# First layer norm unrolled four stages deep, with the tables and the zeroing of a graph kernel rearranged around it

## The edit

The edge tables are no longer made ahead of the layer norm: the arithmetic that splits the edge columns goes to GpSimd, the copies of those columns out of PSUM to ScalarE, and the step tables (`TABLES`) are put between the layer norm's steps on VectorE, their small products between the transposes. The reads of `d_seq`, `d_next` and the biases go behind those of x, each weight slab between two tiles of x. The tiles `xn` and `xin` now lie inside `adj`. `adj` is zeroed by GpSimd in eight pieces, four outside those tiles and four over them once every tile is transposed. The layer norm is four stages deep (lags 0, 1 and 3). The first products start behind the fifth transposed tile instead of the sixth, all but one piece of them lie in `early`, the first copy out of their banks runs inside the layer norm, and the last turn of slab 0 is done in the loop's first round. The diff, cut:

```diff
@@ -187,9 +189,10 @@
         tabc = S("tabc", [1, FAST], I32)
-        L = Region(R_ACC)
+        L = Region(R_A)
         xn = L("xn", [P, 2, D], F32)
         xin = L("xin", [P, AHEAD, D], F32)
+        LN_CELLS = (L.at - R_A) // 4
@@ -368,33 +371,26 @@
             e.memset(ones[:], 1.0).then_inc(s_ones, 1)
...
-        @on("sync")
-        def _(e):
-            e.dma_start(s_rows[:], I["src"].rearrange("(t p n) -> p t n", p=80, n=P)).then_inc(s_small[1], 16)
-            for b, name in ((0, "L0_gnn_b0"), (2, "L0_ffn_rb1")):
-                e.dma_start(bias[:, b, :], I[name].rearrange("(k p) -> p k", p=128),
...
         @on("scalar")
         def _(e):
             e.dma_start(d_rows[:], I["dst"].rearrange("(t p n) -> p t n", p=80, n=P)).then_inc(s_small[0], 16)
-            e.dma_start(d_seq[:], I["dst"].rearrange("(p n) -> p n", p=P)).then_inc(s_seq, 16)
-            e.wait_ge(s_ones, 3)
-            e.dma_start(d_next[0:P - 1, :], I["dst"][1:1 + (P - 1) * NCH].rearrange("(p n) -> p n", p=P - 1)).then_inc(s_seq, 16)
-            e.dma_start(d_next[P - 1:P, 0:NCH - 1], I["dst"][1 + (P - 1) * NCH:E].rearrange("(p n) -> p n", p=1)).then_inc(s_seq, 16)
+            e.dma_start(s_rows[:], I["src"].rearrange("(t p n) -> p t n", p=80, n=P)).then_inc(s_small[1], 16)
             e.wait_ge(s_id, 1)
-            e.activation(adj[:].rearrange("p t n -> p (t n)"), zero[0:P, :].to_broadcast([P, NT * N]), ACT.Copy).then_inc(s_az, 1)
+            e.activation(rstd[0:1, 0, 3:4], zero[0:1, :], ACT.Sqrt)
+            e.wait_ge(s_etp, 1)
+            e.activation(dcol[:], ps[0:P, 0, 0:NCH], ACT.Copy).then_inc(s_cols, 1)
+            e.wait_ge(s_etp, 2)
+            e.activation(scol[:, 0:NCH], ps[0:P, 1, 0:NCH], ACT.Copy).then_inc(s_cols, 1)
...
             e.wait_ge(s_small[0], 16)
             e.tensor_copy(d_rowf[:], d_rows[:]).then_inc(s_ecast, 1)
             e.wait_ge(s_small[1], 16)
             e.tensor_copy(s_rowf[:], s_rows[:]).then_inc(s_ecast, 1)
+            link(e.tensor_copy(col[0:NW, 0:1], edge_i[:]))
+            link(e.tensor_scalar(col[0:NW, 1:2], col[0:NW, 0:1], float(W), None, ALU.add))
+            link(e.memset(col[:, 9:10], 0.0))
+            link(e.memset(col[:, 15:16], -float(SPAN)))
+            link(e.tensor_copy(step_n[:], step_i[:]))
...
+            def rounded(out, in_, d):
+                link(e.tensor_scalar(out, in_, 1.0 / d, 0.5 / d - 0.5, ALU.mult, ALU.add))
+                link(e.tensor_scalar(out, out, ROUND, ROUND, ALU.add, ALU.subtract))
+            own, tile = key[:, 0:NCH], scol[:, 0:NCH]
+            e.wait_ge(s_cols, 2)
+            rounded(own, tile, P)
+            link(e.tensor_scalar(part[:], own, -float(P), None, ALU.mult))
+            link(e.tensor_tensor(tile, tile, part[:], ALU.add))
+            link(e.tensor_scalar(own, own, float(W), None, ALU.mult))
+            link(e.tensor_tensor(own, own, dcol[:], ALU.add))
+            rounded(part[:], dcol[:], W)
+            link(e.tensor_scalar(part[:], part[:], float(SPAN - W), None, ALU.mult))
+            link(e.tensor_tensor(own, own, part[:], ALU.add))
+        def link_on(e):
             n = [0]
             def link(ins):
                 n[0] += 1
                 ins.then_inc(s_tb, 1)
                 e.wait_ge(s_tb, n[0])
-            def rounded(out, in_, d):
...
-            e.wait_ge(s_etp, 1)
-            link(e.tensor_copy(dcol[:], ps[0:P, 0, 0:NCH]))
...
-            e.wait_ge(s_etp, 3)
-            link(e.tensor_copy(scol[:, 0:NCH], ps[0:P, 1, 0:NCH]))
-            rounded(key[:, 0:NCH], scol[:, 0:NCH], P)
...
-            e.wait_ge(s_seq, 48)
-            link(e.tensor_tensor(junk[:], d_seq[:], d_next[:], ALU.is_gt))
-            link(e.tensor_reduce(col[:, 8:9], junk[:], AX.X, ALU.add))
-            e.sem_inc(s_ecast, 1)
...
-            e.tensor_copy(ones_r[:], ones[0:P, :]).then_inc(s_tab, 1)
+            return link
@@ -502,25 +463,86 @@
             turn(0, d_rowf)
-            e.wait_ge(s_tb, 1)
+            turn(1, s_rowf)
+            e.wait_ge(s_cols, 1)
             for bank, row in ((2, 0), (3, P - 1)):
...
             mm.then_inc(s_etp, 1)
-            turn(1, s_rowf)
-            e.wait_ge(s_iota, 9)
-            e.wait_ge(s_ecast, 3)
-            e.matmul(ps[0:NW, 4, 0:1], earlier[:], col[0:NW, 4:5], start=True, stop=True).then_inc(s_etp, 1)
...
+        def tables_between(e, i):
+            if i == 4:
+                e.wait_ge(s_iota, 9)
+                e.wait_ge(s_ecast, 3)
+                e.matmul(ps[0:NW, 2, 480:481], earlier[:], col[0:NW, 4:5], start=True, stop=True).then_inc(s_etp, 1)
...
+            if i == NT:
+                e.wait_ge(s_ecast, 6)
+                e.matmul(ps[0:1, 2, 496:497], ones[0:P, 0:1], col[:, 8:9], start=True, stop=True).then_inc(s_etp, 1)
...
+        def runs_table(e, link):
+            e.wait_ge(s_iota, 14)
+            e.wait_ge(s_etp, 3)
+            link(e.tensor_scalar(junk[0:NW, :], ps[0:NW, 3, 0:NCH], low_, None, ALU.is_lt))
+            link(e.tensor_reduce(c0, junk[0:NW, :], AX.X, ALU.add))
...
+        def falls_table(e, link):
+            e.wait_ge(s_tab, 1)
+            link(e.tensor_reduce(col[:, 8:9], falls[:], AX.X, ALU.max))
+            link(e.tensor_scalar(col[:, 8:9], col[:, 8:9], 0.0, None, ALU.is_gt))
+            e.sem_inc(s_ecast, 1)
...
+        def chunk_table(e, link):
+            link(e.scalar_tensor_tensor(out=junk[0:1, 0:FAST], in0=step_n[0:1, :], scalar=float(G),
+                                        in1=ps[0:1, 2, 256:256 + FAST], op0=ALU.mult, op1=ALU.add))
+            link(e.tensor_scalar(col[0:1, 14:15], ps[0:1, 2, 496:497], 0.0, None, ALU.is_gt))
+            e.sem_inc(s_ecast, 1)
...
+            link(e.tensor_scalar(tabc[:], junk[0:1, 0:FAST], col[0:1, 13:14], float(NCH), ALU.max, ALU.min))
+            e.tensor_copy(ones_r[:], ones[0:P, :]).then_inc(s_tab, 1)
+        TABLES = {1: runs_table, 6: first_table, 8: past_table, 11: falls_table}
@@ -538,18 +561,27 @@
-        @on("scalar")
-        def _(e):
-            slab_high(e, 0, l0_win[0], 16, l0_wok[0])
-            e.wait_ge(s_ecast, 2)
-            slab_high(e, 1, l0_win[1], 16, l0_wok[1])
         @on("gpsimd")
         def _(e):
-            e.wait_ge(s_tab, 1)
-            for u in range(2):
-                rest_slab(e, u, l0_wok[u], 1)
+            rest_slab(e, 0, l0_wok[0], 1)
+            e.wait_ge(s_etp, 2)
+            rest_slab(e, 1, l0_wok[1], 1)
+            e.wait_ge(s_seq, 48)
+            e.tensor_copy(falls[:], d_seq[:]).then_inc(s_falls, 1)
+            e.tensor_copy(part[:], d_next[:]).then_inc(s_falls, 1)
+            e.wait_ge(s_falls, 2)
+            e.tensor_tensor(falls[:], falls[:], part[:], ALU.subtract).then_inc(s_tab, 1)
+            cells = adj_f.rearrange("p t n -> p (t n)")
+            at = [LN_CELLS + i * (NT * N - LN_CELLS) // 4 for i in range(5)]
+            for a, b in zip(at, at[1:]):
+                e.memset(cells[:, a:b], 0.0).then_inc(s_az, 1)
+            e.wait_ge(s_rows_done, 2 * NT)
+            at = [i * LN_CELLS // 4 for i in range(5)]
+            for a, b in zip(at, at[1:]):
+                e.memset(cells[:, a:b], 0.0).then_inc(s_az, 1)
+        s_rows_done = sem("ln0_tp")
@@ -558,34 +590,46 @@
             of = lambda d, i: d[i * P:(i + 1) * P, :]
             x_in = [sem(f"{tag}_in{i}") for i in range(AHEAD)]
             st = sem(f"{tag}_st")
+            inv = sem(f"{tag}_inv")
             sq = sem(f"{tag}_sq")
             xr = sem(f"{tag}_xr")
-            tp = sem(f"{tag}_tp")
+            tp = s_rows_done
             hi = sem(f"{tag}_hi")
             lo = sem(f"{tag}_lo")
+            DEEP = 3
             def along(*stages):
-                for t in range(NT + 2):
+                for t in range(NT + DEEP):
                     for lag, part in stages:
                         if 0 <= t - lag < NT:
                             part(t - lag, (t - lag) % 2)
+                    yield t
             @on("sync")
             def _(e):
-                def load(i, u):
+                def load(i):
                     if i >= AHEAD:
                         e.wait_ge(xr, i - AHEAD + 1)
                     by_rows(e, rows(i), of(src, i), x_in[i % AHEAD])
-                for i in range(AHEAD):
-                    load(i, i % 2)
-                for u, w in enumerate((I["L0_gnn_W_neigh0"], I["L0_gnn_W_self0"])):
-                    e.dma_start(w_raw[:, u, :, :], view(w)[:, :, 0:128]).then_inc(l0_win[u], 16)
                 for i in range(NT):
-                    if i + AHEAD < NT:
-                        load(i + AHEAD, i % 2)
+                    load(i)
+                    if i == 3:
+                        e.dma_start(w_raw[:, 0, :, :], view(I["L0_gnn_W_neigh0"])[:, :, 0:128]).then_inc(l0_win[0], 16)
+                    if i == 6:
+                        e.dma_start(w_raw[:, 1, :, :], view(I["L0_gnn_W_self0"])[:, :, 0:128]).then_inc(l0_win[1], 16)
+                    if i == 7:
```

(192 more changed lines are left out.)

16 lines of the change are left out of this document (4 added, 12 removed).

## The computation

```python
def _layernorm(x, axis=-1, eps=1e-05):
    m = jnp.mean(x, axis=axis, keepdims=True)
    v = jnp.var(x, axis=axis, keepdims=True)
    return (x - m) / jnp.sqrt(v + eps)

# x: (1250, 1024); src, dst: (40000,) int32, dst sorted
def _sage_layer(h, edge_src, edge_dst, deg_inv, W_self, W_neigh, b):
    msg = h[edge_src]
    agg = jax.ops.segment_sum(msg, edge_dst, num_segments=h.shape[0])
    mean = agg * deg_inv[:, None]
    return h @ W_self + mean @ W_neigh + b
...
h = jax.nn.relu(_sage_layer(x, src, dst, deg_inv, W_self0, W_neigh0, b0))
out = _sage_layer(h, src, dst, deg_inv, W_self1, W_neigh1, b1)
```

## Baseline

| what | value |
|---|---|
| median of 3 runs | 1178.7 us (1177.22 to 1178.97) |
| the profiled execution's own time | 1178.53 us |
| its span in the trace | 1176.7 us |
| TensorE busy over the span | 1082.0 us (92%) |
| VectorE, ScalarE, GpSimd busy | 630.8, 446.1, 153.8 us |

### Its profile

One profiled execution on the slowest core, in us unless ns is written; L12 is line 12 of the kernel. 1 busy time (PEld: TensorE's weight loads), 2 busy tenths in 40 slices (PEclk: granted clock), 3 DMA queues, 4 the chain that ended last, 5 costly groups with the idle time before them and its releaser, 6 DMA issues.

```text
span 1176.7 us, 18108 instructions
## 1 busy us (share of the span) xinstructions
PE 1082.0 (92%) x6504; PEld 1025.6 (87%) x6504; DVE 630.8 (54%) x1115; ACT 446.1 (38%) x935; POOL 153.8 (13%) x171
## 2 busy tenths in 40 slices
PE   2699999999989999999999999999995599999984
PEld 1699999999989999999998999999994588898883
DVE  5738888888743353235333432642224467777762
ACT  5644444435311222121222021553332466666651
POOL 2000000000000001000100200014421223343311
PEclk9999999999999999999999999999997699999977
DMA  5402332123126560034003400765560779999973
GB/s 130 138 15 88 102 102 67 58 82 102 67 67 206 167 183 1 1 101 114 6 1 125 118 1 1 215 209 155 171 215 0 291 224 299 279 268 262 247 179 54
DMA packets 73658, 150.45 MB, mean 128 GB/s; under 512 B 12346, under 2 KB 51191, under 8 KB 69073
## 3 DMA queue, kind: packets, MB, share of 16 engines
q1 hardware_dynamic: 61117, 112.34, 30.8%
q0 software_dynamic: 11840, 36.22, 12.3%
q10 hardware_dynamic: 596, 0.48, 0.1%
HBM read 109.97 MB, written 44.53 MB: 131 GB/s over the span
## 4 chain that ended last, share of the span: by engine, by line
PE 76%; DVE 8%; DMA 5%; issue 5%; ACT 4%; DVEq 1%; ACTq 0%; POOL 0%; POOLq 0%; SPq 0%; PEld 0%
PE ps L1384 19%; PE ps L866 13%; PE ps L1456 9%; PE ps L1115 8%; PE ps L1423 7%; PE ps L2012 5%; DMA out<-o_rows,to_i 4%; PE ps L732 3%; PE ps L670 2%; PE ps L2028 2%; DVE w_lo L2094 2%; ACT w_hi L2048 1%; PE ps L654 1%; PE ps L1998 1%; DVE key_hot L725 1%
## 5 line engine op out<-in xcount | busy, mean ns | idle before, releaser
L739 DVE TENSOR_TENSOR adj<-ps,adj 125x250 f32 x212 | 87.8, 414 | 43.5 <-PE ps L732 35.4
L866 PE MATMUL ps<-h_lo,w_hi 128*128 128x418 f32 x336 | 108.5, 371 | 0.0
L1346 POOL TENSOR_TENSOR s_rows<-s_rows,b1t 125x1368 f32<-125x1368 f32 (+3 forms) x9 | 23.5, 2627 | 625.7 <-DMA s_rows<-in_x 625.7
L866 PE MATMUL ps<-h_hi,w_hi 128*128 128x418 f32 x336 | 100.3, 379 | 0.0
L1423 PE MATMUL ps<-z_hi,adj 125*125 125x342 f32 (+1 forms) x300 | 95.1, 322 | 1.6 <-DVE s_rows L1655 1.6
L1423 PE MATMUL ps<-z_lo,adj 125*125 125x342 f32 (+1 forms) x300 | 94.3, 319 | 1.9 <-issue 1.9
L866 PE MATMUL ps<-h_hi,w_lo 128*128 128x418 f32 x336 | 93.5, 359 | 0.0
L2012 PE MATMUL ps<-xt_hi,w_hi 128*128 128x256 f32 (+1 forms) x272 | 82.7, 304 | 10.1 <-DVE w_lo L2094 8.6
L1115 PE MATMUL ps<-adj,y_hi 125*128 125x416 f32 (+1 forms) x240 | 86.7, 361 | 3.4 <-issue 3.4
L2094 DVE TENSOR_TENSOR w_lo<-w_raw,w_hi 128x2048 fp32r<-128x2048 f32 x34 | 76.5, 2289 | 21.3 <-ACT w_hi L2048 19.9
L1115 PE MATMUL ps<-adj,y_lo 125*128 125x416 f32 (+1 forms) x240 | 86.2, 359 | 0.4 <-issue 0.4
(11 more groups left out here) (294 smaller groups left out, 2691.6 us busy)
## 6 DMA issues: line engine op xcount, KB each, us to landing
w_raw<-in_L_ffn_ew SPq DMA_DIRECT2D x34, 1024.0 KB
xin<-in_x SPq DMA_DIRECT2D x10, 448.0 KB
t_d<-xn SPq DMA_DIRECT2D x10, 448.0 KB
base<-x_d POOLq DMA_DIRECT2D x10, 448.0 KB, 4.1
out<-base POOLq DMA_DIRECT2D x10, 448.0 KB, 3.4
y_d<-y_hi SPq DMA_DIRECT2D x7, 625.0 KB
y_d<-y_lo SPq DMA_DIRECT2D x7, 625.0 KB
self_d<-self SPq DMA_DIRECT2D x7, 625.0 KB
```

Of the source, the lines that this page charges most:

```text
L739: e.tensor_tensor(cols, ps[0:P, 5 + b % 2, 0:KW].rearrange("p (t w) -> p t w", t=NT), cols, ALU.add).then_inc(self.took, 1)
L866: mm = e.matmul(BANK(m, own, c), wt[:, own, k, :], ht[:, k, a:a + w], start=(k == 0 and p == 0), stop=(k == KT - 1 and p == 2))
```

## Forecast, written ahead of the run

The opening before the loop over slabs 1 to 7 was taken as the bound. First products at about 28 us, plus 36 + 1, put the loop at 65 us against 84.4; 1178.7 - 19 = 1160 us, range 1154 to 1167.

## Measured

The kernel needs nearly the same time, 0.48% less.

The kernel takes 1173.72 us (median of 13 runs, 1170.84 to 1177.44) against 1178.55 us before in the same sittings (13 runs): the ratio is 0.9952, with a 95% interval from 0.9936 to 0.9968. That is 4.8 us faster, or 0.48%; 19 us had been forecast. The profiled spans differ by 5.7 us (1176.7 and 1171.0 us).

What follows compares the result with a forecast made beforehand.

Steps and rivals of the forecast that it cites:

- The layer norm no longer waits for the tables and starts at about 6 us: Opening before the loop: statistics begin when the first tile lands, about 6 us, instead of the layer norm's 21.98 us.
- A step is then bounded by VectorE's own work, 3.4 us: Layer norm, per tile: statistics 2 x 0.68, low parts 2 x 0.66, small operations and gaps about 0.55; some 3.4 us.
- Behind the first product lies the same TensorE work as before, and it takes about 37 us to the loop: First slab product to loop: TensorE work of 48.7 to 84.4 us unchanged, counted as 36 + 1 us after about 28.
- Two more tiles of transposes lie behind the first product: TensorE between first product and loop: two more tiles of transposes add 2 x 0.86 us, less a little for the postponed turn.
- The sum: Loop start: about 28 + 36 + 1 = 65 us against 84.4, 19 us less, so 1178.7 - 19 = 1160 us.
- Reads of x stay just ahead: Layer norm's input: 12 reads of 0.51 MB at about 215 GB/s take 29 us and stay just ahead.
- Zeroing on GpSimd costs nothing if it is a plain fill: Last 6144 columns, from near 46 us: 14 us at w_lo's pace, costing 3 to 6; plain fill half or less, free.
- GpSimd excludes VectorE from the memory and costs 20 us: Opening, strongest opposing case: both chains stretch by 20 us and more, about 1183 us; slower by over 0.2% given 0.03.
- Nothing behind the loop's start changes: Rest of the kernel after the loop's start: unchanged, so the whole 19 us gain reaches the kernel time.

## Afterwards

### Why the prediction was wrong in size and right in direction

The main cause first. The change moved the first slab product forward by 14.5 us (34.24 us instead of 48.74) and gave 8.1 us of it back before the loop over slabs 1 to 7 (77.78 instead of 84.16). 5.4 us of what was given back is a circle of waits between two in-order queues: from the first product to the loop it was 43.5 us, and 38.1 with the circle opened. VectorE stood 4.84 us at a step table for a small product that TensorE had queued behind 12 slab products; TensorE then stood 4.68 us for the `xn` whose statistics lay behind VectorE's wait; then its clock was at 0.50, the lower of its two levels, until about 58 us. With that small product alone issued two tiles sooner the loop started at 72.0 us, and the kernel took 1168.45 us instead of 1173.72. The rest of the missing gain lies for the most part ahead of the first product, in a layer norm that is still a ring.

The other 2.7 us (38.1 us with the circle opened, 35.4 before the change) are read from rows and were not taken apart by a run. In them are 0.86 us for the transposes of one more tile, which now lie behind the first product, a wait of 0.85 us that is left, and 0.91 us for two products of the step tables, which before the change stood ahead of the layer norm. Against these, TensorE's last wait before the loop is 0.31 us instead of 1.56. Taken together these leave about 1.3 us open.

Point by point:

- *The layer norm no longer waits for the tables and starts at about 6 us.* Right: the first statistics run at 5.91 us instead of 21.98.
- *A step is then bounded by VectorE's own work, 3.4 us.* This step failed. It took the four lags for independence. But ScalarE issues `h_hi` behind the `xn` of a later tile, and VectorE puts the statistics behind the `h_lo` that waits for that `h_hi`: a ring of 4.08 us, with 1.30 us of idle VectorE and 1.71 us of idle ScalarE in every step. With the statistics put ahead of that `h_lo`, and nothing else, a step took 2.82 us, the first slab product started at 29.3 us (28 had been predicted), and the kernel took 1166.72 us. VectorE then had no pause in a step, so the bound was the right one once the ring was open, and its size was too large: the terms given add up to 3.2 us, and 2.8 were measured, as the durations of neighbours in VectorE's rows overlap a little. With the lags and the order of before put back and the rest of the change kept, a step took 3.82 us and the kernel 1167.07 us, so the depth was no gain in the order that it was given.
- *Behind the first product lies the same TensorE work as before, and it takes about 37 us to the loop.* This step failed too, and by a little more. It was 43.5 us (34.24 to 77.78), because the prediction counted the tables' durations on VectorE and not their place in TensorE's queue. With the small product two tiles sooner it was 38.1 us (33.9 to 72.0).
- *Two more tiles of transposes lie behind the first product.* It is one: five tiles instead of four, since the products start behind the fifth tile instead of the sixth. That takes 0.86 us off the forecast and explains nothing of the miss.
- *The sum.* Predicted loop start 65 us, measured 77.8: 6.2 us of the 12.8 are the late first product, 6.5 us the longer way from there. With both edits, the small product two tiles sooner and the statistics ahead of the first low part, the loop started at 66.6 us and the kernel took 1164.89 us, ratio 0.9878 to before. Both reasons together therefore account for nearly all of the difference in the loop's start.
- *Reads of x stay just ahead.* True while the ring set the pace. With both edits the chain that ended last has 8.02 us of a read of x in it, from 26.59 us.
- *Zeroing on GpSimd costs nothing if it is a plain fill.* Right in the cost: the last 6144 columns took 5.35 us. They started at 60.40 us, not near 46, as the last transposes were late with the rest, and ended at 65.75, 12 us ahead of the loop's start.
- *GpSimd excludes VectorE from the memory and costs 20 us* didn't happen at that size: `h_lo` has 0.67 us and the statistics of a half tile 0.68, beside a fill or not. In small it shows. In the changed kernel one operation of the tables on VectorE took 1.24 us until GpSimd's last fill had ended, where it had taken 0.32 before the change, and nothing waited for it; with the small product two tiles sooner another took 2.38 us instead of 0.32, in the chain to the 0.85 us of TensorE's wait.
- *Nothing behind the loop's start changes.* Right as far as the rows show it: 6.4 us at the loop's start are 6.5 us at 321 us. The medians are 4.8 us apart; the remainder is within what runs of one kernel differ by, and stays open.

### What to carry to other kernels

A step of a deeper software pipeline is no shorter than the longest ring of waits in it, and each engine's order within a step is part of that ring: write down for one step what each queue waits for at its head, and follow the waits until they close, before dividing work by engines. An operation put between others to fill gaps carries its queue's backlog with it; a tiny product that another engine stands for belongs ahead of the bulk work, not behind it. And when a kernel's start is moved forward by many microseconds but its next stage by few, compare the two starts and look for the pause between them.

### What the runs showed of the hardware

- A tensor_scalar of VectorE in SBUF (50 x 212 f32, 0.32 us alone) that started while GpSimd filled `adj` didn't end until the fill had: with the small product two tiles sooner it took 2.38 us from 42.76 to 45.14 us beside a fill from 39.49 to 45.02. With the statistics moved ahead as well it took 2.36 us (37.49 to 39.85) beside a fill from 34.20 to 39.73, and with the lags put back 1.19 us (44.26 to 45.45) beside one from 39.81 to 45.33. It ended 0.12 us behind the fill each time. The fill is four pieces of about 1.38 us. In the first two cases another piece followed the one that the operation had met, and it ended behind the last of them; cutting the fill up didn't help there. The Trainium skill, in SBUF — State Buffer, section "Who interferes with whom", says that a tensor_scalar in a 2-port mode and a GpSimd instruction exclude each other, the one that issues first holding the shared ports for its whole instruction. The times agree with such a hold, and show it lasting over a row of instructions. Operations that read PSUM (`h_lo`, 0.67 us), the statistics (1.28 us for the two halves, as elsewhere) and a tensor_scalar of one column (125 x 1, 0.16 us) showed nothing of it.
- Behind TensorE's pause of 4.68 us its granted clock was 0.50 (1.2 GHz) for the next windows, and slab products started 0.35 us apart instead of 0.19. The length of a pause alone doesn't decide it: with the lags put back, products behind a pause of 2.05 us started 0.35 us apart, and those behind one of 2.23 us, earlier in the same run, 0.19. In every kernel the first slab products also started 0.35 us apart, for the first seven to twelve of them, though the profile's windows read 1.00 there; the pace of the products has to be looked at beside the clock. The Trainium skill, in TensorE: Matmul & The Clock Gate, section "What's actually happening", names the same two levels and has the clock follow how busy the engine has recently been; the pause and the slow first products, which come behind a stretch with TensorE mostly idle, agree. With the small product two tiles sooner the clock stayed at 1.00 from 50 to 60 us.
